# Projecting q for two batches at once, behind K, in a cross-attention and expert kernel

## The chip, the cores and the metric

One core of a Trainium2 chip. The metric is the time of one execution in microseconds (us), the median of several runs. Engines are called TensorE (PE in the profile, its weight loads PEld), VectorE (DVE), ScalarE (ACT), GpSimd (POOL) and SyncE (SP).

## The reference

Sixteen batches of 100 query rows with 256 channels and 361 context rows with 192 channels:

```
x = x + cross_attention(layernorm(x), ctx)      # 16 heads of 64, Wq, Wkv, Wproj
x = x + ffn(layernorm(x))                       # shared SwiGLU and one of 7 experts per token
```

In the attention, `q = x @ Wq`, `k, v = ctx @ Wkv`, `atten = softmax(q k^T / 8)`, and `atten v` is projected by Wproj. The change concerns only `q = x @ Wq`.

## The kernel before

The attention takes some 600 of the 880 us. It runs in steps: one step for each pair of heads of each batch, eight pairs (g = 0 to 7) times sixteen batches, 128 steps. `each_step` writes sixteen steps (two batches, b even and then b odd; par is 0 and 1) per round; round 0 and round 7 are written out, the six between them are a loop. Each engine has its own instruction stream, in the order of the code; semaphores join them. K and q of a pair are needed a whole batch after they are made: step n makes K and q of pair g for batch b + 1 and uses those of batch b.

TensorE's order in step n, with the lines of the profile:

- the scores of step n (L630: three products for each of two heads, in a rounded float32 format, 362 columns)
- probabilities times values for step n - 2 (L645, plain float32, into the first 100 columns of the bank ps_o); it waits for o_ready of the step before
- the output projection of step n - 3 (L656)
- the six transposes of the probabilities of step n - 1 (L664)
- at g = 0 the router's product (L613); at g = 1 to 6 four products for the values of the next batch (L564, 512 columns); at g = 7 transposes of normalised x (L607)
- `project_kq`: two q products (L549, plain float32, 128 x 128 weights, 100 columns; each is two instructions in the trace), four K products (L551, 362 columns)
- the closing product of the values (L570, at g = 1 to 6) and of K (L556), both of 64 rows only

So six steps of eight are "values steps", and g = 7 and g = 0 are not.

VectorE in step n: nmax, the row maximum of the scores (L1054); kT_lo of the K made in the step before (L1025); rinv (L1059), after the exponentials; pT, the copy of the transposes (L1070); o_lo, the low part of the result of probabilities times values (L1074), which raises o_ready to n - 1; then small pieces of the layernorms, at g = 6 two normalisations (L1008).

ScalarE in step n: two exponentials (L862), o_hi (L867), at g = 1 to 6 the copy of the values (L838), then `kq_hi`: kT_hi (L830) and the copy of q to q_raw (L833), both from the bank ps_kq; at g = 7 the copies of transposed x (L851, L852). GpSimd splits q_raw into q_hi and q_lo (`split_q`, L455, L457), multiplies the probabilities by rinv (L470) and splits the context.

Ahead of the loop the eight pairs of batch 0 are projected, q and K in turn, in four banks (`KQ_BANKS`).

Of the kernel before, what the change touches and what calls it, by code (L numbers as in the profile page):

```python
# [19 lines left out]
PAIRS = H // 2  # L20
# [11 lines left out]
GROUPS = ((0, 4), (4, B))  # L32
V_BANKS = (7, 0, 1)
KQ_BANKS = (6, 4, 2, 3)
Q_AT = 384
WARM_UP = 11


# [46 lines left out]
def build(nc, x, ylay, wq, wkv, wproj, bproj, eye, router, rbias, experts, consts, out):  # L85
    xs_dram = nc.dram_tensor("xs_dram", (NTX * T, XW), F32, kind="Internal").ap()
    with ExitStack() as ctx:
# [53 lines left out]
        kT_lo = sb("kT_lo", [128, PAIRS, LKE], F32R)  # L141
        q_hi = sb("q_hi", [128, PAIRS, LQ], F32R)
        q_lo = sb("q_lo", [128, PAIRS, LQ], F32R)
        sb("between", [128, 2 * PAIRS * LQ - 2 * LKA])
        o_hi = sb("o_hi", [128, 2, LQ], F32R)
        o_lo = sb("o_lo", [128, 2, LQ], F32R)
        xn = sb("xn", [LQ, 2, C])

        sb("spare", [128, WITH_WEIGHTS * WROW - sum(taken)])
# [7 lines left out]
        rinv = sb("rinv", [LQ, 2, 2])  # L157
        pT = sb("pT", [KT, 2, NKT, 2, LQ])
        x1T = sb("x1T", [128, CC, LQ])
        q_raw = sb("q_raw", [128, 2, LQ])  # L160
        zeros = sb("zeros", [128, XW])
        one = sb("one", [128, 1])
        attention.close()
# [23 lines left out]
        with ExitStack() as first:  # L187
# [40 lines left out]
        stat_ready, aggr_ready, rstd_ready, xn_ready, xt_ready, xnT_ready = (sem(n) for n in (  # L228
            "stat_ready", "aggr_ready", "rstd_ready", "xn_ready", "xt_ready", "xnT_ready"))

        kq_in_psum, kq_hi_ready, kq_lo_ready, q_hi_ready, q_ready = (sem(n) for n in (
            "kq_in_psum", "kq_hi_ready", "kq_lo_ready", "q_hi_ready", "q_ready"))

        v_in_psum, v_ready = (sem(n) for n in (
            "v_in_psum", "v_ready"))
# [73 lines left out]
        def each_step(eng, step, after=None):  # L309

            for u in range(PER):
                step(0, u)
            with eng.Fori(1, B // 2 - 1) as it:
                for u in range(PER):
                    step(it, u)
            for u in range(PER + 3):
                step(B // 2 - 1, u)
                if after:
                    after(B // 2 - 1, u)
# [92 lines left out]
        def _(pool):  # L412
# [36 lines left out]
            def row_of(b):  # L449
                return x_sb[:, bass.ds(b, 1), :].rearrange("p o c -> p (o c)")  # L450

            def split_q(n1, g):

                pool.wait_ge(kq_hi_ready, n1)
                pool.tensor_tensor(q_hi[:, g, :], q_raw[:, g % 2], one[:].broadcast_to([128, LQ]), ALU.mult).then_inc(q_hi_ready, 1)  # L455
                pool.wait_ge(q_hi_ready, n1)
                pool.tensor_tensor(q_lo[:, g, :], q_raw[:, g % 2], q_hi[:, g, :].bitcast(F32), ALU.subtract).then_inc(q_ready, 1)  # L457

            for g in range(PAIRS - 1):
                split_q(g + 1, g)  # L460

            def step(it, u):
                n, buf = it * PER + u, u % 2
                b = it * 2 + u // PAIRS
                if not (static(it) and n > STEPS - PAIRS):
                    split_q(n + PAIRS, (u - 1) % PAIRS)
                if steps_left(it, u):

                    pool.wait_ge(rinv_ready, n + 1)
                    pool.tensor_tensor(probs[:, buf, :, 0:LKV], probs[:, buf, :, 0:LKV], rinv[:, buf, :].unsqueeze(2).broadcast_to([LQ, 2, LKV]), ALU.mult).then_inc(p_ready, 1)  # L470
                if 1 <= u % PAIRS < 5 and not (static(b) and b + 2 >= B):

                    if u % PAIRS == 1:
                        pool.wait_ge(kq_in_psum, PAIRS * b + PAIRS)
                    if u % PAIRS == 4:
                        pool.wait_ge(p_ready, n + 1)
                    split_y_part(u % PAIRS - 1, b + 2, u // PAIRS)
                if u % PAIRS == 6 and steps_left(it, u):
# [62 lines left out]

        @block.tensor
        def _(pe):
            def project_kq(b, g, par, acc=ps_kq):

                cols = slice(g * 128, (g + 1) * 128)
                parts = ((w_lo, 0, ya_hi), (w_hi, 0, ya_lo), (w_lo, 1, yb_hh), (w_hi, 0, ya_hi))
                for k in range(CC):
                    pe.matmul(acc[:, Q_AT:Q_AT + LQ], wq_sb[:, k, cols], xnT[:, k, bass.ds(b * LQ, LQ)], start=k == 0, stop=k == CC - 1)  # L549
                for i, (w, a, y) in enumerate(parts):  # L550
                    pe.matmul(acc[:, 0:LKE], w[:, 0, a, cols], y[:, par, 0:LKE], start=i == 0, stop=False)  # L551

            def finish_kq(g, par, acc=ps_kq):

                cols = slice(g * 128, (g + 1) * 128)
                pe.matmul(acc[:, 0:LKE], w_hi[0:64, 0, 1, cols], yb_ll[0:64, par, 0:LKE], start=False, stop=True).then_inc(kq_in_psum, 1)  # L556
# [37 lines left out]
            pe.wait_ge(ld_wq, 16)  # L594
            pe.wait_ge(xnT_ready, 2)
            for g in range(PAIRS):
                if g >= len(KQ_BANKS):
                    pe.wait_ge(kq_lo_ready, g - len(KQ_BANKS) + 1)
                project_kq(0, g, 0, ps[:, KQ_BANKS[g % len(KQ_BANKS)], :])
                finish_kq(g, 0, ps[:, KQ_BANKS[g % len(KQ_BANKS)], :])  # L600

            pe.wait_ge(v_ready, VU)

            def transpose_x(i):

# [10 lines left out]
            def step(it, u):  # L616
# [15 lines left out]
                if steps_left(it, u, 2):  # L632
# [2 lines left out]
                    pe.wait_ge(pT_ready, n - 1)  # L635
                    if not (static(it) and n < 3):
                        pe.wait_ge(o_ready, n - 2)
                    if static(it) and n == 2:
                        pe.wait_ge(v_ready, VU)
                    elif gv == 0:  # L640
                        pe.wait_ge(v_ready, VU * (it * 2 + u // PAIRS) + VU)
# [36 lines left out]
                if g == PAIRS - 1:  # L678

                    if more:  # L680
                        pe.wait_ge(v_ready, VU * (b + 2))
                    else:
                        pe.wait_ge(logit_ready, b - 1)
                    if not (static(b) and b + 2 >= B):
                        pe.wait_ge(xn_ready, b + 3)
                        last = transpose_x(0)
                    if not (static(b) and b == 0):
                        pe.wait_ge(x1n_ready, b)
                        last = transpose_x(1)
                    last.then_inc(xt_ready, 1)  # L690
                if more and steps_left(it, u):

# [1 line left out]
                        pe.wait_ge(y_split, b + 2)  # L694
                        pe.wait_ge(xnT_ready, b + 2)
                    pe.wait_ge(kq_lo_ready, n + PAIRS)
                    project_kq(b + 1, g, 1 - par)
                    if 1 <= g < 1 + VU:
                        finish_v(g - 1, 1 - par)
                    finish_kq(g, 1 - par)  # L700

            def shared_up(c, m):

# [109 lines left out]
        def _(act):  # L813
# [10 lines left out]
            act.activation(w_lo[0:64, 0, 1], w_raw[0:64, 0, 1], ACT.Copy)  # L824
            act.activation(w_hi[:, 0], w_raw[:, 0], ACT.Copy).then_inc(w_rounded, 1)

            def kq_hi(n1, g, acc=ps_kq):

                act.wait_ge(kq_in_psum, n1)
                act.activation(kT_hi[:, g, :], acc[:, 0:LKE], ACT.Copy)  # L830
                if not (isinstance(n1, int) and n1 < 3):
                    act.wait_ge(q_ready, n1 - 2)
                act.activation(q_raw[:, g % 2, :], acc[:, Q_AT:Q_AT + LQ], ACT.Copy, scale=SCALE).then_inc(kq_hi_ready, 1)  # L833

            def v_copy(n1, i, par, acc=ps_v):

# [5 lines left out]
            act.wait_ge(xt_ready, 2)  # L842
            act.activation(xnT[:, :, 0:2 * LQ], ps_y[:, 0:4 * LQ].rearrange("p (k q) -> p k q", k=CC), ACT.Copy).then_inc(xnT_ready, 2)
            for g in range(PAIRS):
                kq_hi(g + 1, g, ps[:, KQ_BANKS[g % len(KQ_BANKS)], :])

            def copy_xT(i, b):

                x_t = ps_v[:, 0:4 * LQ].rearrange("p (k i q) -> p k i q", k=CC, i=2)[:, :, i, :]
                if i == 1:  # L850
                    act.activation(x1T[:], x_t, ACT.Copy)  # L851
                return act.activation(xnT[:, :, bass.ds(b * LQ, LQ)], x_t, ACT.Copy)  # L852

            def step(it, u):
# [9 lines left out]
                if steps_left(it, u, 2):  # L864

                    act.wait_ge(pv_ready, n - 1)
                    act.activation(o_hi[:, buf, :], ps_o[:, 0:LQ], ACT.Copy).then_inc(o_hi_ready, 1)  # L867
                if more and 1 <= g < 1 + VU:
                    v_copy(VU * (b + 1) + g, g - 1, 1 - par)
                if more and steps_left(it, u):  # L870
                    kq_hi(n + PAIRS + 1, g)
                if static(it) and 1 + STEPS - PAIRS <= n < 1 + STEPS - PAIRS + WS_PARTS:

                    i = n - 1 - (STEPS - PAIRS)
# [7 lines left out]
                if g == PAIRS - 1:  # L882

                    act.wait_ge(xt_ready, b + 3)
                    if not (static(b) and b + 2 >= B):
                        last = copy_xT(0, b + 2)
                    if not (static(b) and b == 0):
                        last = copy_xT(1, b - 1)
                    last.then_inc(xnT_ready, 1)

# [89 lines left out]
        def _(dve):  # L980
# [67 lines left out]
            def step(it, u):  # L1048
# [56 lines left out]
                if g == 6:  # L1105

                    if static(it) and b == 1:
                        dve.wait_ge(rstd_ready, 3)
                    if not (static(b) and b + 2 >= B):
                        dve.wait_ge(xt_ready, b + 2)  # L1110
                        normalise(b + 2, 0, xn_ready)
                    if not (static(b) and b == 0):
                        dve.wait_ge(rstd_ready, b + 2)
                        dve.wait_ge(xt_ready, b + 2)
# [236 lines left out]
```

## Time and profile before

| | |
|---|---|
| median of three runs | 878.52 us (876.05 to 881.46) |
| the profiled execution | 882.44 us, of which the span is 880.6 us |
| granted TensorE clock, mean of the span | 0.965 of 2.4 GHz |
| batches in the steady stretch | 37.0 us each, eight steps |

The span is the time from the first to the last recorded instruction. A piece of the chain of waits is a stretch of time with the instruction whose end released the next one; an end of a matmul is the end of its writing, so that products which follow each other closely have overlapping durations, and the distance of their ends is what each one costs.

### The profile page before, as it was taken

Reading aid. Unit: us, or ns where it says so; the run is one execution under the profiler, and the core shown is the slowest. Engines: PE = TensorE matmul, PEld = TensorE weight load, DVE = VectorE, ACT = ScalarE, POOL = GpSimd, SP = SyncE. Lnnn points to the kernel's source line nnn. Section 1 sums busy time; section 2 is a strip of 40 time slices with the busy share of each in tenths; the row PEclk is TensorE's granted clock in tenths of the full one; section 3 lists DMA queues with packets and bytes.
Section 4 is the critical chain, followed back from the end, with each engine's and each line's share of the span. In section 5 each row is a group of like instructions: output and inputs, shape, how many; then the busy total and the mean of one; then the engine's idle time right before and its main releaser. Section 6 shows DMA issues by size and latency. Waiting matters only on the chain.

```text
span 880.6 us, 18015 instructions
## 1 busy us (share of the span) xinstructions
PE 834.3 (95%) x6366; PEld 696.6 (79%) x6367; DVE 487.6 (55%) x1065; ACT 422.9 (48%) x1216; POOL 465.0 (53%) x544
## 2 busy tenths in 40 slices
PE   8899999999999999999999999997959999899994
PEld 5688888888888888888888888885758888688873
DVE  4367555556565655555555555557376444455552
ACT  4445555554555545545555455554232233455551
POOL 2566655656555565565655655553271610466653
PEclk9999999999999999999999999998579999899998
DMA  8900000000000000000000000000070310931111
GB/s 264 311 25 1 18 1 19 18 2 17 0 17 7 10 17 0 17 1 16 17 0 17 0 0 0 1 2 1 1 304 24 90 35 10 410 65 29 27 26 17
DMA packets 17438, 40.38 MB, mean 46 GB/s; under 512 B 2322, under 2 KB 13338, under 8 KB 16122
## 3 DMA queue, kind: packets, MB, share of 16 engines
q1 hardware_dynamic: 13664, 35.82, 12.2%
q0 software_dynamic: 3184, 3.30, 2.3%
q10 hardware_dynamic: 554, 0.78, 0.3%
q8 instruction: 22, 0.36, 0.2%
q14 instruction: 14, 0.11, 0.0%
HBM read 32.06 MB, written 8.16 MB: 46 GB/s over the span
## 4 chain that ended last, share of the span: by engine, by line
PE 87%; DVE 5%; ACT 3%; DMA 2%; issue 1%; POOL 1%; POOLq 0%; DVEq 0%
PE ps L564 11%; PE ps L551 10%; PE ps L645 9%; PE ps L664 9%; PE ps L630 7%; PE ps L656 7%; PE ps L549 6%; PE ps L788 6%; PE ps L715 5%; PE ps L799 4%; PE ps L570 4%; PE ps L745 3%; PE ps L556 1%; ACT probs L862 1%; PE ps L807 1%
## 5 line engine op out<-in xcount | busy, mean ns | idle before, releaser
L470 POOL TENSOR_TENSOR probs<-probs,rinv 100x722 f32<-100x722 f32 x128 | 178.0, 1390 | 143.6 <-DVE rinv L1059 143.6
L1054 DVE TENSOR_REDUCE nmax<-ps 100x2 f32<-100x722 f32 x128 | 116.3, 909 | 131.1 <-PE ps L630 129.8
L862 ACT ACTIVATE probs<-ps,nmax 100x361 f32<-100x361 f32 x256 | 141.8, 560 | 64.4 <-DVE nmax L1054 62.5
L838 ACT ACTIVATE v_sb<-ps 121x512 f32<-121x512 f32 x96 | 57.4, 598 | 187.3 <-PE ps L570 187.3
L664 PE MATMUL ps<-ident,probs 100*121 100x100 f32 x768 | 103.2, 271 | 0.7 <-POOL probs L470 0.7
L645 PEld LDWEIGHTS ps<-pT,v_sb 121*64 121x64 f32 x1536 | 72.0, 140 | 35.7 <-issue 30.5
L1070 DVE COPY pT<-ps 121x600 f32<-121x600 f32 x128 | 98.2, 767 | 3.6 <-PE ps L664 3.6
L645 PE MATMUL ps<-pT,v_sb 121*64 121x100 f32 x1536 | 97.4, 263 | 2.3 <-DVE o_lo L1074 2.0
L455 POOL TENSOR_TENSOR q_hi<-q_raw,one 128x100 fp32r<-128x100 f32 x128 | 45.2, 353 | 100.1 <-ACT q_raw L833 100.0
L664 PEld LDWEIGHTS ps<-ident,probs 100*121 100x121 f32 x768 | 96.1, 191 | 1.4 <-POOL probs L470 1.2
L520 POOL TENSOR_TENSOR w_up_lo<-w_ex,w_up_hi 128x1408 fp32r<-128x1408 f32 x16 | 53.5, 3343 | 71.5 <-ACT w_up_hi L932 34.6
L549 PEld LDWEIGHTS ps<-xnT,wq_sb 128*128 128x128 f32 x512 | 74.4, 191 | 11.8 <-issue 3.3
L830 ACT ACTIVATE kT_hi<-ps 128x362 fp32r<-128x362 f32 x128 | 60.0, 469 | 47.9 <-PE ps L556 47.9
L1059 DVE RECIPROCAL rinv<-rsum 100x2 f32<-100x2 f32 x128 | 21.3, 166 | 109.2 <-ACT probs L862 109.2
L549 PE MATMUL ps<-xnT,wq_sb 128*128 (+1 forms) x512 | 77.5, 274 | 1.6 <-DVE kT_lo L1025 0.9
L1025 DVE TENSOR_TENSOR kT_lo<-ps,kT_hi 128x362 fp32r<-128x362 f32 x128 | 67.3, 526 | 13.5 <-ACT q_raw L833 13.5
L630 PE MATMUL ps<-kT_hi,q_lo 64*100 64x362 f32 x256 | 55.9, 344 | 5.4 <-ACT probs L862 5.3
L457 POOL TENSOR_TENSOR q_lo<-q_raw,q_hi 128x100 fp32r<-128x100 f32 x128 | 50.8, 397 | 10.0
L556 PE MATMUL ps<-yb_ll,w_hi 64*128 64x362 f32 x128 | 55.0, 430 | 0.0
L551 PE MATMUL ps<-ya_hi,w_lo 128*128 128x362 f32 x128 | 53.2, 415 | 0.0
L630 PE MATMUL ps<-kT_hi,q_hi 64*100 64x362 f32 x256 | 53.0, 329 | 0.0
L630 PE MATMUL ps<-kT_lo,q_hi 64*100 64x362 f32 x256 | 52.7, 328 | 0.0
(173 smaller groups left out, 1992.8 us busy)
## 6 DMA issues: line engine op xcount, KB each, us to landing
w_ex<-experts SPq DMA_DIRECT2D x7, 2176.0 KB, 12.8
y_raw<-ylay SPq DMA_DIRECT2D x15, 364.0 KB, 3.1
xs_dram<-zeros SPq DMA_DIRECT2D x1, 2838.0 KB, 21.8
w_sh<-experts SPq DMA_DIRECT2D x1, 2176.0 KB, 12.4
xs<-xs_dram SPq DMA_DIRECT2D x16, 129.0 KB, 2.1
w_sh<-wkv SPq DMA_DIRECT2D x2, 1024.0 KB, 7.4
out<-x_sb SPq DMA_DIRECT2D x4, 400.0 KB
x_sb<-x SPq DMA_DIRECT2D x3, 400.0 KB
```

Source lines behind the costliest of these rows:

```text
L470: pool.tensor_tensor(probs[:, buf, :, 0:LKV], probs[:, buf, :, 0:LKV], rinv[:, buf, :].unsqueeze(2).broadcast_to([LQ, 2, LKV]), ALU.mult). ...
L549: pe.matmul(acc[:, Q_AT:Q_AT + LQ], wq_sb[:, k, cols], xnT[:, k, bass.ds(b * LQ, LQ)], start=k == 0, stop=k == CC - 1)
L551: pe.matmul(acc[:, 0:LKE], w[:, 0, a, cols], y[:, par, 0:LKE], start=i == 0, stop=False)
L556: pe.matmul(acc[:, 0:LKE], w_hi[0:64, 0, 1, cols], yb_ll[0:64, par, 0:LKE], start=False, stop=True).then_inc(kq_in_psum, 1)
L564: pe.matmul(acc[:KT, :], y[:, par, rows], w[:, 1, a, cols], start=m == 0, stop=False)
L630: last = pe.matmul(ps_s[:LQ, h, 0:LKE], qq[rows, g, :], kk[rows, g, :], start=m == 0, stop=m == 2)
L645: last = pe.matmul(ps_o[64 * h:64 * h + 64, 0:LQ], v_sb[:, pv, j, cols], pT[:, buf, j, h, :], start=j == 0, stop=j == NKT - 1)
L664: last = pe.transpose(ps_t[:KT, h, j * LQ:(j + 1) * LQ], probs[:, 1 - buf, h, j * KT:(j + 1) * KT], ident[:LQ, :LQ])
L862: last = act.activation(probs[:, buf, h, 0:LKV], ps_s[:LQ, h, 0:LKV], ACT.Exp, bias=nmax[:, buf, h:h + 1], scale=1.0, accum_out=rsum[:, bu ...
L1025: dve.tensor_tensor(kT_lo[:, g, :], acc[:, 0:LKE], kT_hi[:, g, :].bitcast(F32), ALU.subtract).then_inc(kq_lo_ready, 1)
L1054: dve.tensor_reduce(nmax[:, buf, :], ps_s[:LQ, :, 0:LKV], AX.X, ALU.max, negate=True).then_inc(nmax_ready, 1)
L1070: dve.tensor_copy(pT[:, 1 - buf, :, :, :].rearrange("p j h q -> p h j q"), ps_t[:KT, :, 0:NKT * LQ].rearrange("p h (j q) -> p h j q", j=NK ...
```

## The change

q of pair g is made for two batches at once: one product has 200 columns, the rows of x of batch b + 1 and b + 2, which lie side by side in xnT. It is made only in steps of odd b (par is 1), eight steps for two batches. Its place in the step is behind the four K products and ahead of the closing products. Its result goes to columns 100 to 299 of ps_o, the bank of probabilities times values, so a wait for o_ready of the same step stands ahead of it; and the next probabilities times values wait for q_copied. ScalarE copies both batches' q in one instruction, ahead of the values' copy; the second batch's q waits in q_raw (now ten slots) until GpSimd splits it eight steps later. The normalised x is transposed one batch earlier. Ahead of the loop, q is made for the batches 0 and 1, in two banks of its own. Round 6 is written out, so that the loop has five rounds.

```diff
-            def project_kq(b, g, par, acc=ps_kq):
+            def project_q(b, g, acc):
+
+                cols = slice(g * 128, (g + 1) * 128)
+                for k in range(CC):
+                    last = pe.matmul(acc, wq_sb[:, k, cols], xnT[:, k, bass.ds(b * LQ, 2 * LQ)], start=k == 0, stop=k == CC - 1)
+                last.then_inc(q_in_psum, 1)
+
+            def project_k(g, par, acc=ps_kq):
 
                 cols = slice(g * 128, (g + 1) * 128)
                 parts = ((w_lo, 0, ya_hi), (w_hi, 0, ya_lo), (w_lo, 1, yb_hh), (w_hi, 0, ya_hi))
-                for k in range(CC):
-                    pe.matmul(acc[:, Q_AT:Q_AT + LQ], wq_sb[:, k, cols], xnT[:, k, bass.ds(b * LQ, LQ)], start=k == 0, stop=k == CC - 1)
                 for i, (w, a, y) in enumerate(parts):
                     pe.matmul(acc[:, 0:LKE], w[:, 0, a, cols], y[:, par, 0:LKE], start=i == 0, stop=False)
...
             for g in range(PAIRS):
+                if g == 0:
+                    pe.wait_ge(v_ready, VU)
+                if g >= len(Q_BANKS):
+                    pe.wait_ge(q_copied, g - len(Q_BANKS) + 1)
+                project_q(0, g, ps[:, Q_BANKS[g % len(Q_BANKS)], 0:2 * LQ])
...
                     pe.wait_ge(pT_ready, n - 1)
                     if not (static(it) and n < 3):
                         pe.wait_ge(o_ready, n - 2)
+                    if past(n, 0) and (u == 0 or PAIRS < u < PER and more):
+                        pe.wait_ge(q_copied, PAIRS + it * PAIRS + (u - PAIRS if u else 0))
...
                     pe.wait_ge(kq_lo_ready, n + PAIRS)
-                    project_kq(b + 1, g, 1 - par)
+                    project_k(g, 1 - par)
+                    if par == 1:
+
+                        pe.wait_ge(o_ready, n - 1)
+                        project_q(b + 1, g, ps_o[:, LQ:3 * LQ])
                     if 1 <= g < 1 + VU:
                         finish_v(g - 1, 1 - par)
-                    finish_kq(g, 1 - par)
+                    finish_k(g, 1 - par)
...
+            def q_copy(n1, count, g, acc):
+
+                act.wait_ge(q_in_psum, count)
                 if not (isinstance(n1, int) and n1 < 3):
                     act.wait_ge(q_ready, n1 - 2)
-                act.activation(q_raw[:, g % 2, :], acc[:, Q_AT:Q_AT + LQ], ACT.Copy, scale=SCALE).then_inc(kq_hi_ready, 1)
+                now, later = g % 2, 2 + g
+                act.activation(q_raw[:, now:later + 1:later - now, :], acc.rearrange("p (i q) -> p i q", i=2), ACT.Copy, scale=SCALE).then_inc(q_copied, 1)
...
+                if more and par == 1 and steps_left(it, u):
+                    q_copy(n + PAIRS + 1, PAIRS + it * PAIRS + g + 1, g, ps_o[:, LQ:3 * LQ])
                 if more and 1 <= g < 1 + VU:
                     v_copy(VU * (b + 1) + g, g - 1, 1 - par)
                 if more and steps_left(it, u):
-                    kq_hi(n + PAIRS + 1, g)
+                    k_hi(n + PAIRS + 1, g)
```

## Rows read from the trace of the kernel before

**Rows 1.** The page, part 1: busy time, share of the span, instructions.

```profile
PE 834.3 (95%) x6366; PEld 696.6 (79%) x6367; DVE 487.6 (55%) x1065; ACT 422.9 (48%) x1216; POOL 465.0 (53%) x544
```

**Rows 2.** The chain of waits from 306 us: start, length, what (times in us).

```profile
306.59 0.67 PE ps L645 x12
307.25 0.52 PE ps L656 x3
307.78 0.62 PE ps L664 x6
308.39 0.94 PE ps L564 x4
309.33 0.42 PE ps L549 x4
309.75 0.68 PE ps L551 x4
310.44 0.36 PE ps L570
310.80 0.54 PE ps L630 x6
```

**Rows 3.** Timeline of TensorE around 309 us: start, length, instructions.

```profile
309.17 0.58 PE L549 MATMUL ps<-xnT,wq_sb 128*128 x4
309.53 0.41 PE L551 MATMUL ps<-ya_hi,w_lo 128*128 128x362 f32 x1
```

**Rows 4.** The chain of waits, steps g = 7 and g = 0.

```profile
293.52 0.67 PE ps L645 x12
...
296.81 0.34 PE ps L556
...
297.67 0.67 PE ps L645 x12
...
301.82 0.67 PE ps L645 x12
```

**Rows 5.** Timelines of DVE and ACT at 288 to 310 us.

```profile
291.88 1.60 DVE L1008 TENSOR_SCALAR xn<-x_sb,mv,rstd 100x256 f32 x2
...
296.50 0.25 DVE L1074 TENSOR_TENSOR o_lo<-ps,o_hi 128x100 fp32r<-128x100 f32 x1
...
306.62 0.91 DVE L1054 TENSOR_REDUCE nmax<-ps 100x2 f32<-100x722 f32 x1 [1.57 <-PE ps L630]
...
308.66 0.25 ACT L867 ACTIVATE o_hi<-ps 128x100 fp32r<-128x100 f32 x1
...
309.56 0.25 DVE L1074 TENSOR_TENSOR o_lo<-ps,o_hi 128x100 fp32r<-128x100 f32 x1
```

**Rows 6.** Timeline in the last batch: o_lo and the load that waits.

```profile
609.26 0.25 DVE L1074 TENSOR_TENSOR o_lo<-ps,o_hi 128x100 fp32r<-128x100 f32 x1
...
609.63 0.57 PEld L645 LDWEIGHTS ps<-pT,v_sb 121*64 121x64 f32 x12 [0.71 <-DVE pT L1070]
```

**Rows 7.** Groups by line; the chain of waits in the experts' part.

```profile
L556 PE MATMUL ps<-yb_ll,w_hi 64*128 64x362 f32 x128 | 55.0, 430 | 0.0
...
800.31 2.79 PE ps L799 x12
```

**Rows 8.** The chain ahead of the loop and early in it; ACT's copy of transposed x.

```profile
25.15 0.62 PE ps L549 x4
...
51.86 1.71 DVE wp_lo L1104
...
297.71 0.34 ACT L852 ACTIVATE xnT<-ps 128x200 f32 x1
```

**Rows 9.** The last batch: timeline, busy times with granted clock (PEclk), chain.

```profile
603.64 0.62 PE L630 MATMUL ps<-kT_hi,q_lo 64*100 64x362 f32 x2 [1.89 <-ACT probs L862]
...
604.00:606.00 2.00, 2.00 (x19) 1.29 (x17) 2.00 (x4) 0.73 (x1) 1.25 (x1) 0.50 0.00 0
...
619.45 1.20 PE ps L645 x12
```

More of the change, by code:

```diff
@@ L34 @@
 KQ_BANKS = (6, 4, 2, 3)
-Q_AT = 384
+Q_BANKS = (5, 7)
 WARM_UP = 11
@@ L143, in build @@
         q_lo = sb("q_lo", [128, PAIRS, LQ], F32R)
-        sb("between", [128, 2 * PAIRS * LQ - 2 * LKA])
+        q_raw = sb("q_raw", [128, 2 + PAIRS, LQ])
+        sb("between", [128, PAIRS * LQ - 2 * LKA])
         o_hi = sb("o_hi", [128, 2, LQ], F32R)
-        o_lo = sb("o_lo", [128, 2, LQ], F32R)
         xn = sb("xn", [LQ, 2, C])
@@ L159, in build @@
         x1T = sb("x1T", [128, CC, LQ])
-        q_raw = sb("q_raw", [128, 2, LQ])
+        o_lo = sb("o_lo", [128, 2, LQ], F32R)
         zeros = sb("zeros", [128, XW])
@@ L229, in build @@
             "stat_ready", "aggr_ready", "rstd_ready", "xn_ready", "xt_ready", "xnT_ready"))
-        kq_in_psum, kq_hi_ready, kq_lo_ready, q_hi_ready, q_ready = (sem(n) for n in (
-            "kq_in_psum", "kq_hi_ready", "kq_lo_ready", "q_hi_ready", "q_ready"))
+        kq_in_psum, kq_hi_ready, kq_lo_ready, q_in_psum, q_copied, q_hi_ready, q_ready = (sem(n) for n in (
+            "kq_in_psum", "kq_hi_ready", "kq_lo_ready", "q_in_psum", "q_copied", "q_hi_ready", "q_ready"))
         v_in_psum, v_ready = (sem(n) for n in (
@@ L312, in each_step @@
                 step(0, u)
-            with eng.Fori(1, B // 2 - 1) as it:
+            with eng.Fori(1, B // 2 - 2) as it:
                 for u in range(PER):
                     step(it, u)
+            for u in range(PER):
+                step(B // 2 - 2, u)
             for u in range(PER + 3):
@@ L450, in row_of, with split_q @@
                 return x_sb[:, bass.ds(b, 1), :].rearrange("p o c -> p (o c)")
-            def split_q(n1, g):
+            def split_q(n1, g, at):
                 pool.wait_ge(kq_hi_ready, n1)
-                pool.tensor_tensor(q_hi[:, g, :], q_raw[:, g % 2], one[:].broadcast_to([128, LQ]), ALU.mult).then_inc(q_hi_ready, 1)
+                pool.tensor_tensor(q_hi[:, g, :], q_raw[:, at], one[:].broadcast_to([128, LQ]), ALU.mult).then_inc(q_hi_ready, 1)
                 pool.wait_ge(q_hi_ready, n1)
-                pool.tensor_tensor(q_lo[:, g, :], q_raw[:, g % 2], q_hi[:, g, :].bitcast(F32), ALU.subtract).then_inc(q_ready, 1)
+                pool.tensor_tensor(q_lo[:, g, :], q_raw[:, at], q_hi[:, g, :].bitcast(F32), ALU.subtract).then_inc(q_ready, 1)
             for g in range(PAIRS - 1):
-                split_q(g + 1, g)
+                split_q(g + 1, g, g % 2)
             def step(it, u):
@@ L465, in step @@
                 if not (static(it) and n > STEPS - PAIRS):
-                    split_q(n + PAIRS, (u - 1) % PAIRS)
+                    gq = (u - 1) % PAIRS
+                    split_q(n + PAIRS, gq, 2 + gq if 1 <= u <= PAIRS else gq % 2)
                 if steps_left(it, u):
@@ L543, in _, with finish_k @@
         def _(pe):
-            def project_kq(b, g, par, acc=ps_kq):
+            def project_q(b, g, acc):
[4 more added lines that the diff above has]
+            def project_k(g, par, acc=ps_kq):
                 cols = slice(g * 128, (g + 1) * 128)
                 parts = ((w_lo, 0, ya_hi), (w_hi, 0, ya_lo), (w_lo, 1, yb_hh), (w_hi, 0, ya_hi))
-                for k in range(CC):
-                    pe.matmul(acc[:, Q_AT:Q_AT + LQ], wq_sb[:, k, cols], xnT[:, k, bass.ds(b * LQ, LQ)], start=k == 0, stop=k == CC - 1)
                 for i, (w, a, y) in enumerate(parts):
                     pe.matmul(acc[:, 0:LKE], w[:, 0, a, cols], y[:, par, 0:LKE], start=i == 0, stop=False)
-            def finish_kq(g, par, acc=ps_kq):
+            def finish_k(g, par, acc=ps_kq):
                 cols = slice(g * 128, (g + 1) * 128)
@@ L596, in _ @@
             for g in range(PAIRS):
+                if g == 0:
[3 more added lines that the diff above has]
+                project_q(0, g, ps[:, Q_BANKS[g % len(Q_BANKS)], 0:2 * LQ])
                 if g >= len(KQ_BANKS):
                     pe.wait_ge(kq_lo_ready, g - len(KQ_BANKS) + 1)
-                project_kq(0, g, 0, ps[:, KQ_BANKS[g % len(KQ_BANKS)], :])
-                finish_kq(g, 0, ps[:, KQ_BANKS[g % len(KQ_BANKS)], :])
-            pe.wait_ge(v_ready, VU)
+                project_k(g, 0, ps[:, KQ_BANKS[g % len(KQ_BANKS)], :])
+                finish_k(g, 0, ps[:, KQ_BANKS[g % len(KQ_BANKS)], :])
             def transpose_x(i):
@@ L637, in step @@
                         pe.wait_ge(o_ready, n - 2)
+                    if past(n, 0) and (u == 0 or PAIRS < u < PER and more):
+                        pe.wait_ge(q_copied, PAIRS + it * PAIRS + (u - PAIRS if u else 0))
+                    if static(it) and n == 2:
+                        pe.wait_ge(q_copied, PAIRS)
                     if static(it) and n == 2:
@@ L683, in step @@
                         pe.wait_ge(logit_ready, b - 1)
-                    if not (static(b) and b + 2 >= B):
-                        pe.wait_ge(xn_ready, b + 3)
+                    if not (static(b) and b + 3 >= B):
+                        pe.wait_ge(xn_ready, b + 4)
                         last = transpose_x(0)
@@ L688, in step @@
                         pe.wait_ge(x1n_ready, b)
-                        last = transpose_x(1)
+                    last = transpose_x(1)
                     last.then_inc(xt_ready, 1)
@@ L825, in _, with k_hi @@
             act.activation(w_hi[:, 0], w_raw[:, 0], ACT.Copy).then_inc(w_rounded, 1)
-            def kq_hi(n1, g, acc=ps_kq):
+            def k_hi(n1, g, acc=ps_kq):
                 act.wait_ge(kq_in_psum, n1)
-                act.activation(kT_hi[:, g, :], acc[:, 0:LKE], ACT.Copy)
+                act.activation(kT_hi[:, g, :], acc[:, 0:LKE], ACT.Copy).then_inc(kq_hi_ready, 1)
+            def q_copy(n1, count, g, acc):
+                act.wait_ge(q_in_psum, count)
                 if not (isinstance(n1, int) and n1 < 3):
                     act.wait_ge(q_ready, n1 - 2)
-                act.activation(q_raw[:, g % 2, :], acc[:, Q_AT:Q_AT + LQ], ACT.Copy, scale=SCALE).then_inc(kq_hi_ready, 1)
+                now, later = g % 2, 2 + g
+                act.activation(q_raw[:, now:later + 1:later - now, :], acc.rearrange("p (i q) -> p i q", i=2), ACT.Copy, scale=SCALE).then_inc(q_copied, 1)
             def v_copy(n1, i, par, acc=ps_v):
@@ L844, in _, with copy_xT @@
             for g in range(PAIRS):
-                kq_hi(g + 1, g, ps[:, KQ_BANKS[g % len(KQ_BANKS)], :])
-            def copy_xT(i, b):
+                q_copy(g + 1, g + 1, g, ps[:, Q_BANKS[g % len(Q_BANKS)], 0:2 * LQ])
+                k_hi(g + 1, g, ps[:, KQ_BANKS[g % len(KQ_BANKS)], :])
+            def copy_xT(i, b, after_attention=True):
                 x_t = ps_v[:, 0:4 * LQ].rearrange("p (k i q) -> p k i q", k=CC, i=2)[:, :, i, :]
-                if i == 1:
+                if i == 1 and after_attention:
                     act.activation(x1T[:], x_t, ACT.Copy)
@@ L884, in step @@
                     act.wait_ge(xt_ready, b + 3)
-                    if not (static(b) and b + 2 >= B):
-                        last = copy_xT(0, b + 2)
-                    if not (static(b) and b == 0):
+                    if static(b) and b == 0:
+                        copy_xT(0, 2)
+                        last = copy_xT(1, 3, after_attention=False)
+                    else:
+                        if not (static(b) and b + 3 >= B):
+                            copy_xT(0, b + 3)
                         last = copy_xT(1, b - 1)
@@ L1108, in step @@
                         dve.wait_ge(rstd_ready, 3)
[L1109 to L1112, printed above, removed]
+                    dve.wait_ge(xt_ready, b + 2)
+                    if static(b) and b == 0:
+                        normalise(2, 0, xn_ready)
+                        normalise(3, 1, xn_ready)
+                    else:
+                        if not (static(b) and b + 3 >= B):
+                            normalise(b + 3, 0, xn_ready)
                         dve.wait_ge(rstd_ready, b + 2)
-                        dve.wait_ge(xt_ready, b + 2)
                         normalise(bo, 1, x1n_ready)
```

## The prediction

> **What bounds the kernel now.** I read the page first, then the chain that ended last, then the timeline of single steps. The busy shares [rows 1] name TensorE, with 95%; the others have 48 to 55%. That alone doesn't say what an added wait costs, so the chain of waits is needed: in one values step (a step that also projects a part of the values, six of each eight) it never leaves TensorE [rows 2]. The step is 4.76 us from one end of the scores to the next (306.59 to 310.80 + 0.54, that is 311.35 before rounding). Its pieces: 0.67 probabilities times values, 0.52 output projection, 0.62 transposes, 0.94 values product, 0.42 q product, 0.69 K product, 0.36 for the two closing products of 64 rows, 0.54 scores. The steps without values (g = 7 and g = 0) are also TensorE's from end to end: 293.52 to 297.67 is 4.15, 297.67 to 301.82 is 4.15 [rows 4]. So in the steady stretch each tenth taken from TensorE counts, and each wait put before it too.
>
> The other thing to read is when DVE's o_lo is written, since the moved q product now waits for it. I measure from the end of the scores. DVE starts nmax 0.03 later, then follow the exponentials, ScalarE's o_hi, DVE's pT and o_lo; o_lo ends at 309.56 + 0.25 = 309.81, which is 3.22 after the scores [rows 5]. The same distance stands in the step g = 7, where o_lo ends at 296.75, 3.23 after 293.52 [rows 4, 5]. This distance doesn't depend on what TensorE does behind the transposes: it is a second chain, hidden today.
>
> **The q product itself.** Per step, now: four pairs of load and product (two k, two instructions each), 0.42 [rows 2]. A load of 128 columns paces them, 0.105 each; 100 columns need less. With 200 columns the stream decides. The nearest row is the plain float32 product of 256 columns (L799, the experts' down projection): twelve in 2.79, 0.233 each, one uncovered load included [rows 7]; without it about 0.215, and times 200/256 that is 0.17 (bounds 0.167 and 0.182). Four make 0.68 for two batches, against 0.84: the gain looked for is 0.16 for a pair of steps, 64 pairs, some 10 us.
>
> The Trainium skill, page TensorE: Matmul & The Clock Gate, section Back-to-back issue gap, gives a sustained 131 ns per product at 512 columns. By that rule 200 columns would again be paced by the load, and some 64 x 4 x 0.06 = 15 us more would be gained. The trace speaks against it: the 512-column values products take 0.94 for four, 0.235 each [rows 2]; the sum goes by the trace.
>
> **Steps without q (b even).** 64 steps lose 0.42 and the 0.02 of a change between number formats (the last q product ends at 309.17 + 0.58 = 309.75, the first K product at 309.53 + 0.41 = 309.94, 0.19 behind it [rows 3]; the K products stand 0.17 apart, 0.68 for four), 0.44 in all. What is late next? K's product waits for kT_lo of the step before as it does today, at the same place ahead of q. DVE ends two normalisations at g = 6 at 291.88 + 1.60 = 293.48, right when the next maximum is due [rows 5]; when the step shrinks by 0.44, that maximum is 0.4 late. Nobody pays: in g = 7 the exponentials are needed only by the next scores, over a microsecond later, and o_lo at 3.6 is still in time for a step of 3.7. GpSimd's splits hang on the same events and have slack (its busy share is 53%). The first three steps of the first batch are bound by other engines (DVE's split of the output weights, 1.71, is on the chain up to 53.57 [rows 8]), so I count 61 x 0.44 = 26.8 us **gained**.
>
> **Steps with q (b odd, 56 of them in seven batches).** Here K comes straight behind the values: its end moves from 310.44 to 310.00, so 3.41 behind the scores. The q product may then start only when o_ready says that o_lo of this same step is done. The count confirms it: in step n the wait is for n - 1, which is what this step's o_lo makes it. Behind the waiting load stand, in order, the other q products, both closing products and the next scores; and with the scores everything of DVE and ScalarE. So the second chain turns into the bound:
> - o_lo ends at 3.22. From DVE to TensorE the handover took 0.12 in the last batch: o_lo ended at 609.26 + 0.25 = 609.51, the waiting load began at 609.63 [rows 6]. The shortest in these rows is 0.03 (scores 306.59 to nmax 306.62 [rows 2, 5]); that and an estimate of 0.2, as far above the row as 0.03 is below it, are the bounds.
> - The load then lies open. A product that had to wait for its load ends 0.43 after the load's start (L556, 362 columns [rows 7]); a q instruction streams about as long (0.17), so 0.44. First q product: 3.22 + 0.12 + 0.44 = 3.78. Without the wait it would be 3.41 + 0.19 = 3.60. So even a values step stands still for 0.18.
> - Three more at 0.17, then 0.36 and 0.54: 5.19, against 4.76, **plus 0.43**. 42 such steps: 18.1 us lost.
> - In the steps without values K ends at 2.86 (K ends where L556's piece begins, 296.81, less 0.44, behind 293.52 [rows 4]); unstalled, the first q product would end at 3.05. It ends at 3.78 all the same: a stall of 0.73. The step is 3.78 + 0.51 + 0.34 + 0.51 = 5.14 against 4.15, **plus 0.99**. 14 of them: 13.9 us lost.
>
> **The other edits.** Ahead of the loop the eight q products cover two batches and still open their step: 0.62 now, 0.2 more than in the loop [rows 2, 8]; 4 x 0.17 + 0.2 = 0.88 then, 8 x 0.26 = 2.1 lost. ScalarE's copy of 200 columns takes 0.34 (row of xnT, same shape [rows 8]); it runs beside the closing products, which take 0.36, so v_copy and k_hi start as now. The added q_copied wait ahead of the next values product of probabilities is met 0.36 behind q; the product comes 0.36 + 0.54 behind it. Transposes of x move one batch earlier, their number stays. The unrolled sixth round adds code only. I cost all these at nothing; if the copy were not covered, it would be 0.34 on ScalarE, which has idle time in each step.
>
> **Sum.** 18.1 + 13.9 + 2.1 - 26.8 = +7.3 us. The profiled run was 882.44 (span 880.6), 3.9 above the median of 878.52 but within a percent; the pieces don't depend on that. Forecast 878.5 + 7.3, rounded to 885.5 us.
>
> **Rivals.**
> 1. *The wait costs nothing*: o_lo is there in time, all q steps run as TensorE's own sum, 4.76 - 0.44 + 0.19 + 0.51 = 5.02, plus 0.26. Then 56 x 0.26 = 14.6, and 14.6 + 2.1 - 26.8 = -10 us: 868.5. For it: in values steps only 0.18 separate the two. Against: in the 14 steps without values o_lo comes 0.36 behind K's end [rows 4, 5], whatever the handover. 10%.
> 2. *The load runs ahead of the wait*, or the handover is 0.03: then each q step saves about 0.1, 56 x 0.1 = 5.6: 880. Against it: in the last batch the load that belonged to a waiting product itself began only behind the release [rows 6]. The Trainium skill, same page, in its first table, has TensorE pull weight loads ahead of running products; by that rule this rival would be the main case, but a load in front of which the wait stands is held in this row. 12%.
> 3. *Slower: TensorE's clock falls.* The two stalls of g = 7 and g = 0 follow each other. In the last batch, where TensorE stood idle for 1.89 ahead of 603.64, the granted clock is 0.50 (1.2 GHz) at 604 to 606, and twelve L645 products later take 1.20 [rows 9] instead of 0.67. It decides if the clock already falls behind stalls of 0.73. If it fell for one step in each of seven batches, 4.3 us of work with about 0.8 more, that is 7 x 3.4 = 24 us: 909.5. 6%.
>
> Forecast case 72%. Its own range comes from the handover (0.03 to 0.2: -5 to +4.5 us), the stream (0.167 to 0.182: 56 + 8 times 0.05, up to +3) and the 61 steps (if late maxima take some back, +2): 880 to 892. **Range** 869 to 893: from rival 1 to the upper end. **Chances**: a measurement of this kernel tells about 1% from no change, that is 8.8 us. Slower by more than that (over 887.3): rival 3 and 0.3 of the forecast case, 28%. Faster (under 869.7): rival 1 mostly, 11%. Between: 61%.
>
> **What the profile after would show.** (a) L549 with 256 instructions instead of 512, 0.17 apart. (b) Idle time of TensorE in front of L549, released by DVE o_lo, 56 times: some 0.1 to 0.2 in values steps, some 0.7 in the others. (c) Distances between starts of nmax: 4.32 and 3.71 for b even, 5.19 and 5.14 for b odd; a pair of batches longer than now by about 1 us. (d) In the chain DVE and ScalarE appear in b odd. Distances of 5.02 for b odd would show rival 1, a granted clock under 1.00 between 60 and 590 us rival 3. The prediction is wrong if o_lo comes earlier than 3.22 behind the scores, or if steps of b even don't shrink by the whole 0.44.

## The result, and the profile after

The changed kernel takes 888.19 us (885.14 to 888.3), the kernel before 878.36 in the same runs: ratio 1.0101, 95% interval 1.0069 to 1.0134. A second round of measurements (e1 below) gave 886.95 and 1.0094, 1.0067 to 1.0121. The forecast was 885.5. The profiled execution took 885.14, its span is 883.3.

The page first. Part 1, and the rows of part 5 on q (out<-in, count, busy us, mean ns, idle us just before and what ended it):

```profile
PE 828.8 (94%) x6110; PEld 679.6 (77%) x6111; DVE 486.8 (55%) x1065; ACT 425.8 (48%) x1152; POOL 464.8 (53%) x544
...
L857 ACT ACTIVATE q_raw<-ps 128x200 f32<-128x200 f32 x64 | 21.6, 338 | 113.1 <-PE ps L551 113.1
...
L551 PE MATMUL ps<-xnT,wq_sb 128*128 (+1 forms) x256 | 60.4, 358 | 7.9 <-DVE o_lo L1104 7.0
...
L551 PEld LDWEIGHTS ps<-xnT,wq_sb 128*128 128x128 f32 x256 | 40.7, 189 | 20.4 <-DVE o_lo L1104 13.4
```

q takes 256 instructions, not 512, and PE is busy for 828.8 us instead of 834.3 [rows 1]. But the kernel is slower, and the reason stands at the end of the last two rows: TensorE is idle in front of q's products and loads, and DVE's o_lo ends that.

A values step of odd b in the chain of waits, to hold against [rows 2]:

```profile
310.27 0.67 PE ps L660 x12
310.94 0.53 PE ps L671 x3
311.47 0.62 PE ps L679 x6
312.09 0.94 PE ps L572 x4
313.03 0.66 PE ps L559 x4
313.69 0.81 PE ps L551 x4
314.50 0.36 PE ps L578
314.86 0.55 PE ps L641 x6
```

From 310.27 to 315.41 it is 5.14 us, against 4.76. The 0.42 of q ahead of K is gone, K takes 0.66 instead of 0.68; q now takes 0.81, though its four products are 0.17 apart, 0.68. The other 0.13 is the stall. The timeline of the step before shows where it comes from:

```profile
308.11 0.25 DVE L1104 TENSOR_TENSOR o_lo<-ps,o_hi 128x100 fp32r<-128x100 f32 x1
...
308.41 0.64 PEld L551 LDWEIGHTS ps<-xnT,wq_sb 128*128 128x128 f32 x4 [0.17 <-DVE o_lo L1104]
```

o_lo ends at 308.36, the first load of q begins at 308.41. In a step without values (g = 0), to hold against [rows 4]:

```profile
300.00 0.92 DVE nmax L1084
...
301.40 0.74 ACT probs L887 x3
...
302.93 0.26 DVE o_lo L1104
303.20 0.14 issue
303.33 0.94 PE ps L551 x4
304.27 0.34 PE ps L564
304.61 0.51 PE ps L641 x5
305.13 0.67 PE ps L660 x12
```

Here the chain isn't TensorE's (K was done at 302.82): it runs through nmax, the exponentials, o_lo and a handover (the time from the end of o_lo to the start of q's load) of 0.14. From 299.98 to 305.13 the step is 5.15 instead of 4.15. The steps of even b have no q at all:

```profile
353.45 0.67 PE ps L660 x12
...
356.22 0.66 PE ps L559 x4
356.87 0.37 PE ps L578
357.24 0.54 PE ps L641 x6
357.78 0.67 PE ps L660 x12
```

4.33 instead of 4.76. Over the whole loop, by the starts of nmax (us from one step to the next, steps g = 0 to 7 in order):

| | kernel before | changed |
|---|---|---|
| even b | 4.16, six of 4.75 to 4.79, 4.15 | 3.70, five of 4.33 to 4.34, 4.62, 3.42 |
| odd b | 4.16, six of 4.75 to 4.81, 4.16 | 5.17, six of 5.12 to 5.16, 5.08 |
| two batches | 73.92 | 74.53 |

The 4.62 and 3.42 (g = 6 and 7) are the two normalisations, which end late and are made up for at once. Seven pairs of batches make 7 x 0.61 = 4.3 us: from the start of batch 1 to that of batch 15 the changed kernel takes 521.3 (76.55 to 597.86), the kernel before 517.05.

### The profile page after: what moved, and what is told of

Its sections match the earlier page's. It is cut to its first block, busy times and chain, and to the rows that moved or that the text cites. A ratio compares the mean times of both kernels' runs of the same rounds, so it can differ in the third digit from the quotient of the medians.

```text
span 883.3 us, 17401 instructions
## 1 busy us (share of the span) xinstructions
PE 828.8 (94%) x6110; PEld 679.6 (77%) x6111; DVE 486.8 (55%) x1065; ACT 425.8 (48%) x1152; POOL 464.8 (53%) x544
## 4 chain that ended last, share of the span: by engine, by line
PE 79%; DVE 9%; ACT 5%; issue 3%; POOL 2%; DMA 2%; DVEq 0%; POOLq 0%; ACTq 0%
PE ps L572 10%; PE ps L559 8%; PE ps L660 8%; PE ps L679 7%; PE ps L641 7%; PE ps L807 6%; PE ps L671 6%; PE ps L551 6%; PE ps L734 5%; PE ps L818 4%; PE ps L578 4%; PE ps L764 3%; ACT probs L887 3%; DVE nmax L1084 2%; PE ps L564 1%
## 5 line engine op out<-in xcount | busy, mean ns | idle before, releaser
L857 ACT ACTIVATE q_raw<-ps 128x200 f32<-128x200 f32 x64 | 21.6, 338 | 113.1 <-PE ps L551 113.1
L551 PE MATMUL ps<-xnT,wq_sb 128*128 (+1 forms) x256 | 60.4, 358 | 7.9 <-DVE o_lo L1104 7.0
L551 PEld LDWEIGHTS ps<-xnT,wq_sb 128*128 128x128 f32 x256 | 40.7, 189 | 20.4 <-DVE o_lo L1104 13.4
```

Source lines behind the costliest of these rows:

```text
L551: last = pe.matmul(acc, wq_sb[:, k, cols], xnT[:, k, bass.ds(b * LQ, 2 * LQ)], start=k == 0, stop=k == CC - 1)
```

## The experiments

Times are medians; "changed" is the changed kernel.

**e1: the changed kernel again.** No edit.

> The changed kernel once more, unchanged. The step distances of the two profiles differ by only +0.61 us per pair of batches and by +4.45 us at the start of the last batch's second step chain (597.86 against 593.41), while the medians differ by 9.8. Theory A (the stall alone): the attention part again shows +4.5, and the rest of the difference is the spread of the later parts, so over five rounds the ratio comes out between 1.004 and 1.008. Rival (something behind the attention is slowed too): the ratio stays near 1.011 and the later parts of this profile are 4 to 6 us longer than those of the kernel before.

Measured: 886.95, ratio 1.0094 (1.0067 to 1.0121). Batch 1 to batch 15 took 521.38 again, so the steps are the same to 0.1 us; the ratio is above what theory A allowed, yet the rival fails too: behind the start of batch 15 this profile has 287.6 us and the first one 285.5, the first profile of the kernel before 287.2. The excess had to be ahead of batch 1 or in the trace of before that I used.

**e5: the kernel before again.** No edit.

> The kernel before once more, unchanged, for a second trace of it. In the first four runs of the changed family the medians lie some 4 us further from the kernel before than seven times their step distances say (changed kernel: +8.9 against +4.3; o_lo first: -5.8 against -9.9). Theory A (the trace of before that the distances are taken from was one of its slow executions, by 4 us, outside of the steps): the ratio is 1.000 and this profile, if it is near 878, is shorter than the first one in the parts behind 593 us and the same in its steps. Rival (the steps of before themselves vary): distances differ from 73.92 us per pair.

Measured: 877.83, ratio 0.9994 (0.997 to 1.0019). The steps are the same again (73.92), and the span is 876.7 instead of 880.6: the first trace of before was a long one, by 0.9 ahead of batch 15 and by 3.1 behind it. With fourteen traces, five with the old q and nine with the new, the rest can be placed: behind the start of batch 15 the means are 285.1 and 284.9, no difference; ahead of batch 1 they are 74.7 and 77.3, so 2.6 more. That is 2.0 for the q block ahead of the loop, which the prediction had, less the 0.9 that the first batch gains, and 1.5 that lies ahead of any changed instruction. There the start of the first q product takes one of three values by the granted clock (the rows are of e6, the changed kernel and e1):

```profile
11.00:24.00 13.00, 11.94 (x48) 7.14 (x49) 6.54 (x15) 6.30 (x10) 2.57 (x3) 1.00 0.94 243
```
```profile
11.00:24.00 13.00, 11.75 (x37) 6.56 (x38) 6.62 (x15) 5.86 (x8) 2.71 (x3) 0.87 0.92 244
```
```profile
11.00:24.00 13.00, 12.72 (x34) 6.82 (x34) 6.50 (x15) 5.24 (x7) 2.26 (x3) 0.74 0.92 237
```

With a clock (third column from the right) of 1.00, 0.87 and 0.74 in this stretch q starts at 21.8, 23.5 and 24.9. The old kernels drew 21.8 twice and 23.5 three times, the new ones 23.5 four times and 25.0 five times. Whether that is chance or an effect of the longer written-out code I can't tell from these. So 4.3 of the steps and 2.6 ahead make 6.9, inside the interval of the measured difference (6.0 to 11.8 us), below its middle.

**e2: o_lo ahead of pT.**

```diff
+                if steps_left(it, u, 2):
+                    dve.wait_ge(o_hi_ready, n - 1)
+                    dve.tensor_tensor(o_lo[:, buf, :], ps_o[:, 0:LQ], o_hi[:, buf, :].bitcast(F32), ALU.subtract).then_inc(o_ready, 1)
                 if steps_left(it, u, 1):
                     dve.wait_ge(pT_in_psum, n)
                     dve.tensor_copy(pT[...]...)
-                if steps_left(it, u, 2):
-                    ...
```

> The changed kernel with o_lo ahead of pT on VectorE, nothing else. o_lo then ends 2.6 us behind the scores instead of 3.22. Theory (the wait for o_lo is what the q steps pay): steps of odd b fall from 5.14 to 5.03 with values and from 5.08 to about 4.45 without, 14 to 15 us less than the changed kernel, some 873.5, about 5 us under the kernel before. Rival (the 200-column products or the place are slow by themselves): no change, 888.

Measured: 872.17, ratio 0.9931 (0.9909 to 0.9954). Steps of odd b: 4.98 to 5.03 with values, 4.47 and 4.56 without; two batches 72.50. The same q products, at the same place, in the same bank, without a stall:

```profile
301.48 0.66 PE ps L559 x4
302.14 0.68 PE ps L551 x4
302.81 0.36 PE ps L578
```

0.68 for q, as the distance of 0.17 says. Two instructions of VectorE exchanged are worth 14.8 us, and turn 1% slower into 0.7% faster.

**e3: o_lo late.** Two extra copies into unused columns, only for odd b.

```diff
+                    if u >= 8 and not (static(it) and it == B // 2 - 1):
+                        dve.tensor_copy(w_hi_row[:LQ, 4 * HD:4 * HD + 250], ps_t[:LQ, 0, 0:250])
+                        dve.tensor_copy(w_lo_row[:LQ, 4 * HD:4 * HD + 250], ps_t[:LQ, 1, 0:250])
                     dve.tensor_copy(pT[...]...)
```

> The changed kernel with two extra copies of 250 columns on VectorE ahead of pT in steps of odd b (not in the last batch), so that o_lo ends some 0.55 us later. Theory: each of 56 q steps grows by that amount, +31 us, 919. Rival (the wait has slack): under +5 us.

Measured: 919.67, ratio 1.0491 (1.045 to 1.0531). The copies move pT by 0.64 (323.56 to 324.20), and the steps of odd b grow by 0.64 to 0.66, from 5.14 to 5.79, from 5.08 to 5.74: one for one. From batch 1 to batch 15 that makes 36.2 us (557.6 against 521.4 in e1). The medians differ by 32.7, and the part behind batch 15 is 2 us shorter in this trace than the mean of all.

```profile
323.56 0.40 DVE L1101 CAST w_hi<-ps 100x250 fp32r<-100x250 f32 x1
323.87 0.41 DVE L1102 CAST w_lo<-ps 100x250 fp32r<-100x250 f32 x1
324.20 0.77 DVE L1103 COPY pT<-ps 121x600 f32<-121x600 f32 x1
324.88 0.25 DVE L1107 TENSOR_TENSOR o_lo<-ps,o_hi 128x100 fp32r<-128x100 f32 x1
```

**e11: the same copies in the kernel before.**

> The kernel before with the same two extra copies on VectorE that made the changed kernel 33 us slower. Theory: there TensorE doesn't wait for this step's o_lo, so VectorE has the room, and the time stays within 2 us of 878. Rival (the copies cost by themselves): +30 us.

Measured: 879.08, ratio 1.0013 (0.9987 to 1.0039). VectorE had the room; what costs in e3 is the wait, not VectorE's time.

**e6: o_lo ahead of pT in the kernel before.**

> The kernel before with o_lo ahead of pT on VectorE. There nothing of TensorE's waits for o_lo in its own step, so every theory of the wait says: no change, 878, step distances 4.76 and 4.15. If it were faster by 10 us or more, the gain of the same swap in the changed kernel would not be the wait's.

Measured: 877.66, ratio 0.9999 (0.998 to 1.0019). The exchange is worth nothing where q doesn't wait for it.

**e4: q in a bank of the transposes.**

```diff
-                        pe.wait_ge(o_ready, n - 1)
-                        project_q(b + 1, g, ps_o[:, LQ:3 * LQ])
+                        pe.wait_ge(pT_ready, n)
+                        project_q(b + 1, g, ps[:, 3, 3 * LQ:5 * LQ])
```

(the copy reads from there, and the wait for q_copied moves ahead of the transposes)

> The changed kernel with q's result in free columns of a bank of the transposes, so that it waits for pT of this step and not for o_lo, 0.17 us earlier; the next transposes wait for q_copied. Theory: the steps without values gain 0.17 each and those with values about 0.1, some 6.5 us in all, 881.5. Rival (the handover to TensorE is the same whichever event comes, and in steps with values TensorE itself is the bound): only the 14 steps gain, 2.4 us, 886.

Measured: 877.47, ratio 0.9986 (0.9961 to 1.0011). Steps without values went from 5.08 to 4.91 and from 5.17 to 5.00, by the whole 0.17; steps with values from 5.14 to 5.01, where TensorE itself is the bound. From batch 1 to batch 15 that is 8.0 us of the 9.5 measured, more than the 6.5 I had reckoned with, since I had put the stall in values steps at less than the 0.13 that it is.

**e7: two products of 100 columns.** On top of e2.

```diff
-                for k in range(CC):
-                    last = pe.matmul(acc, wq_sb[:, k, cols], xnT[:, k, bass.ds(b * LQ, 2 * LQ)], ...)
+                for i in range(2):
+                    for k in range(CC):
+                        last = pe.matmul(acc[:, i * LQ:(i + 1) * LQ], wq_sb[:, k, cols], xnT[:, k, bass.ds((b + i) * LQ, LQ)], ...)
```

> The changed kernel with o_lo first and with q made by two products of 100 columns instead of one of 200 (eight instructions instead of four, each with its load). Theory (the load paces 100 columns at 0.105, the stream 200 columns at 0.17): q costs 0.84 instead of 0.68 in 64 places, +10 us against the version with 200 columns, 882. Rival (200 columns bring nothing): 872.

Measured: 882.77, ratio 1.0052 (1.003 to 1.0073), 10.6 us more than with 200 columns. The chain of this kernel, q being L552:

```profile
308.93 0.66 PE ps L560 x4
309.59 0.87 PE ps L552 x8
310.46 0.36 PE ps L579
```

0.87 for eight against 0.68 for four. Two batches take 74.03 against 72.50, and seven times 1.53 is 10.7. So doubling the columns does bring its 10 us; it is the wait that took them and more.

**e8: q ahead of K.**

```diff
+                    if par == 1:
+                        pe.wait_ge(o_ready, n - 1)
+                        project_q(b + 1, g, ps_o[:, LQ:3 * LQ])
                     project_k(g, 1 - par)
-                    if par == 1:
-                        ...
```

> The changed kernel with q ahead of K in the step. TensorE then reaches q 0.66 earlier, o_lo is written when it was. Theory: the wait is longer by that, and K comes behind it, so each of 42 steps with values and 14 without grows by about 0.66, +37 us, 925. Rival (the place doesn't matter since something else sets the step): 888.

Measured: 931.96, ratio 1.0627 (1.0576 to 1.0677), 7 us more than expected. Steps with values take 5.85 to 5.90, longer by 0.73 where 0.66 was expected; most of the rest is the handover, 0.12 from the end of o_lo to the load here and 0.05 in the changed kernel. But g = 0 takes 7.35 to 7.46 in five of seven batches. There TensorE stood idle for 1.4 us ahead of q, and the clock falls. It is one long stall and not two: the step before, g = 7 of an even batch, has no q and no stall. Busy times by stretch (the granted clock is the third figure from the right):

```profile
238.00:241.00 3.00, 3.00 (x32) 2.39 (x30) 2.36 (x5) 2.06 (x10) 2.10 (x3) 1.00 0.00 0
242.00:246.00 4.00, 3.08 (x12) 2.69 (x14) 0.74 (x3) 0.34 (x1) 1.29 (x1) 0.68 0.00 0
```

```profile
242.92 1.26 PE ps L551 x4
244.17 1.21 PE ps L559 x4
...
250.26 0.91 PE ps L551 x4
251.18 0.67 PE ps L559 x4
```

```profile
242.92 1.26 PE L551 MATMUL ps<-xnT,wq_sb 128*128 x4 [1.38 <-DVE o_lo L1104]
```

At 242.92 q takes 1.26, K 1.21; at 250.26, with the clock back, 0.91 and 0.67. That is the third rival of the prediction, seen here at some 1.5 us a time where it was priced at 3.4, though not in the changed kernel, whose shorter stalls leave the clock at 1.00 between 100 and 590 us. The length of the one stall doesn't decide it: in the same trace TensorE is idle for 2.2 us ahead of q in batch 1 and for 1.3 in batch 13, and these steps take 5.81 and 5.82, at full clock. In e3, where TensorE is idle for 1.1 to 1.5 us at g = 7 and g = 0 of every odd batch, the clock stays too:

```profile
60.00:600.00 540.00, 501.16 (x4163) 402.60 (x4163) 324.45 (x779) 261.32 (x820) 293.57 (x403) 1.00 0.03 9
```

**e9: o_hi and o_lo early.** On ScalarE, o_hi moves ahead of the exponentials; on VectorE, o_lo moves to right behind nmax.

```diff
                 if steps_left(it, u, 2):
                     act.wait_ge(pv_ready, n - 1)
                     act.activation(o_hi[...]...)
                 if steps_left(it, u):
                     act.wait_ge(nmax_ready, n + 1)
                     ...
```

(On VectorE the block of o_lo moves in the same way.)

> The changed kernel with ScalarE's o_hi ahead of the exponentials and VectorE's o_lo right behind nmax, so that o_lo ends some 1.3 us behind the scores. Theory: no q step waits any more; against the version with o_lo ahead of pT only the steps without values gain (4.47 and 4.57 to 4.41), 1 to 1.5 us, 871. Rival (o_hi pushes the exponentials back and with them the rest): slower than 872.2.

Measured: 867.98, ratio 0.9861 (0.9835 to 0.9887): 1.4% faster than the kernel before, and some 2% faster than the changed one. Steps without values 4.39 and 4.39, with values 4.98 to 5.03.

```profile
298.55 0.91 DVE L1084 TENSOR_REDUCE nmax<-ps 100x2 f32<-100x722 f32 x1 [1.30 <-PE ps L641]
299.50 0.26 DVE L1088 TENSOR_TENSOR o_lo<-ps,o_hi 128x100 fp32r<-128x100 f32 x1
```

o_lo ends at 299.76, 1.23 behind the scores. Two batches take 72.24 against 72.50 in e2, which makes 1.8 us, as expected; the other 2.4 of the 4.2 between the two medians lie outside of the loop's steps, where the start and the later parts vary by as much.

**e12: the same in the kernel before.**

> The kernel before with o_hi and o_lo early as in the first run of this group, for a fair comparison: no change, 878, since nothing waits for o_lo in its own step.

Measured: 878.27, ratio 0.9999 (0.9977 to 1.0021).

**e10: q early too.** On top of e9, q right behind the transposes.

> As the run before, and q moved to right behind the transposes, ahead of the values and of K, where one plain float32 product follows another. Theory: the step pays 0.02 to 0.04 less for changes of format, 1 to 2 us in 56 steps, 869.5; above all, with o_lo early q's place costs nothing, unlike in the run with q ahead of K (931.96). Rival (the place ahead of K costs by itself): over 900.

Measured: 868.93, ratio 0.987 (0.9847 to 0.9894), not different from 867.98. The change of format brings nothing (steps 5.00 to 5.04). But it settles the question of place: with o_lo early, q ahead of the values and of K costs nothing, while with o_lo at its old place (e8) the place ahead of K costs 44 us against the changed kernel, some 7 of them by the fallen clock.

## Why the prediction held, and where a step of it missed

**What bounds.** Held. The second chain, o_lo 3.22 behind the scores, was read from the trace of before, and is there after: o_lo ends at 303.18, 3.20 behind 299.98. Only the values steps needed care, since the two chains met there within 0.2 us: their stall of 0.13 makes 42 x 0.13 = 5.5 us of the loss. With no stall anywhere the kernel is faster, as e9 shows. The first rival, that the wait costs nothing, fell for the changed kernel; its price came out: 868.5 forecast for it, 867.98 measured where the wait is gone. In part that is luck too: between batch 1 and batch 15 e9 gains 11.9 us (505.14 against 517.05) where the rival's own numbers give 10.1, and it reaches batch 1 later than the mean of the kernels with the old q by 3.0, which the rival didn't have.

**The product.** 0.17 per instruction and 0.68 for four: held (e2), as did the gain of some 10 us (e7). The Trainium skill's page TensorE: Matmul & The Clock Gate, section Back-to-back issue gap, with its sustained 131 ns at 512 columns, is not borne out in this kernel's number formats: the values products of 512 columns stand 0.23 us apart (0.94 for four), and a plain float32 q instruction of 200 columns costs 170 ns.

**Steps without q.** 0.44 forecast, 4.33 against 4.76 measured; the late maximum costs nothing, as said. Held in the loop. In the first batch it failed: I counted five steps of 0.44, and got 0.9 in all (36.5 against 37.4, means of nine and five traces), since VectorE has the moments of x to do there and now two normalisations, and its instructions are the chain from step to step there (one step of that batch takes 5.15 instead of 4.79).

**Steps with q.** The step without values was put at 5.14 and is 5.08 and 5.17. The step with values was put at 5.19 and is 5.14. The term that was mis-sized is the handover from o_lo to q's load: I took 0.12 from a load of the last batch. It is 0.05 in 51 of the 56 places (308.36 to 308.41) and 0.14 in the other five (303.18 to 303.32). With values steps of 4.78 on average before, each such step grew by 0.36 and not by 0.43, and 42 x 0.07 = 2.9 of the 3.1 us by which the loop's sum was too high (7.4 forecast, 4.3 measured). How long TensorE had been idle doesn't set it. At g = 7 it stood idle for 0.42, and the handover is 0.05 (o_lo ends at 339.22):

```profile
338.97 0.25 DVE L1104 TENSOR_TENSOR o_lo<-ps,o_hi 128x100 fp32r<-128x100 f32 x1
...
339.27 0.94 PE L551 MATMUL ps<-xnT,wq_sb 128*128 x4 [0.42 <-DVE o_lo L1104]
```

In e2 TensorE is still at K's last product at g = 0 (it ends at 297.03), and the handover is 0.14 all the same (o_lo there ends at 296.79):

```profile
296.53 0.26 DVE L1100 TENSOR_TENSOR o_lo<-ps,o_hi 128x100 fp32r<-128x100 f32 x1
...
296.93 0.64 PEld L551 LDWEIGHTS ps<-xnT,wq_sb 128*128 128x128 f32 x4 [0.21 <-issue]
```

The five places are g = 0 of the odd batches in the loop's rounds (batches 3 to 11), in e1, e2 and e3 as well; in the written-out rounds the same step has 0.05 and takes 5.09. This is the difference between 5.17 at g = 0 and 5.08 at g = 7. What makes that place slower stays open.

**The second rival.** Its first half, a load that runs ahead of its wait, fell: every q load in the timeline begins behind o_lo. Its other half, a handover of 0.03, was nearer to the truth than the forecast case: with 0.05 in 51 places and 0.14 in five the prediction's own sum is 7.3 - 51 x 0.07 + 5 x 0.02 = +3.8 us, 882.3. The Trainium skill, page TensorE: Matmul & The Clock Gate, first table, has weight loads pulled ahead of running products; the trace has them so where no wait stands before them (K's load at 308.05 begins 0.33 before the product ahead of it ends).

**The third rival.** The changed kernel doesn't show it. Its condition was misread: the stalls of g = 7 and g = 0 don't follow each other, since the g = 0 behind g = 7 of an odd batch is that of an even one, which has no q. Eight steps without q lie between them. Where the clock did fall, in e8, one stall was enough.

**Ahead of the loop.** The chain of the changed kernel there, to hold against [rows 8]:

```profile
25.47 0.88 PE ps L551 x4
26.34 0.67 PE ps L559 x4
```

0.87 to 0.88 per pair against 0.62, 2.0 in all: held. ScalarE's copy of both batches takes 338 ns (L857 in the first rows above) and nobody waits for it: held. The 1.5 us by the granted clock ahead of it was in no step of mine.

**The sum.** +7.3 forecast; +4.3 in the steps and +2.6 ahead of them found in the traces, +9.0 to +9.8 measured, with an interval from 6. That both come near to the forecast is partly luck: the loop was too high by 3, the start too low by 2.7, and some 2 to 3 us between the traces and the medians stay unexplained. So the steps account for less than half of the measured difference.

**What stays open.** Whether the start of q at 23.5 or 25.0 instead of 21.8 or 23.5 has to do with the change; why the handover is 0.14 at one place of the loop; and what, besides the length of a stall, makes the clock fall in e8.

## What to carry to other kernels

Merging two products to halve their weight loads was right and worth 1.2%; the bank chosen for the result brought a wait on an event that came 0.1 to 0.7 us too late, and cost more. When work of the bounding engine is moved into another buffer, find when that buffer comes free, measured from the last common event, and hold it against the new place in every kind of step: the rare short steps (a quarter of them here) waited 0.7 us each and made nearly two thirds of the waiting, 10 of 16 us (e9 against the changed kernel). And before the work is moved, look whether the event can be made earlier: here VectorE and ScalarE had the idle time and did it last only because it was written last.

## What was not expected of the hardware

A waiting load on TensorE started 0.05 us behind the end of VectorE's instruction in 51 of 56 places, whether TensorE had just been busy or had been idle for 0.42 (in e3 for 1.1), and 0.14 behind it in the five that are one place of the loop's code. The granted clock fell to 1.2 GHz in e8 behind single idle times of 1.4 us, five times, and not behind one of 2.2 and one of 1.3. It stayed at 2.4 in e3, where the idle times were up to 1.5, and in the changed kernel, where they were up to 0.9 (all are idle times between records in front of L551).
